# Gate items 0 to 3 moved in TensorE's order, and seven transfers held until items are scored

## What was changed

TensorE's list has G0 between X1 and U1, G1 behind Q1, and R5 behind both; G2 and G3 stand one step earlier among Y5, Z4 and Z5. ScalarE's and VectorE's lists are adapted to that. SyncE waits for four scored items before it starts the last image, and for 5, 7, 9, 11, 13 and 14 scored items before six of the late weights (w1 and w2 of layers 0, 1 and 2). No arithmetic is changed.

```diff
-        FRONT_PE = ("R0 Y0 R1 Z0 Y1 Z1 F0 R2 Y2 X0 R3 U0 Y3 Z2 Z3 F1 Q0 R4 Y4 X1 R5 U1 Q1 G0 Y5 G1 Z4 G2 Z5 G3 F2 G4 S0 "
+        FRONT_PE = ("R0 Y0 R1 Z0 Y1 Z1 F0 R2 Y2 X0 R3 U0 Y3 Z2 Z3 F1 Q0 R4 Y4 X1 G0 U1 Q1 G1 R5 G2 Y5 Z4 G3 Z5 F2 G4 S0 "
...
-        FRONT_ACT = ("yc0 rc1 zc0 yc1 zc1 sq0 rc2 yc2 xc0 rc3 yc3 zc2 zc3 sq1 rc4 g0 xc1 yc4 g1 g2 g3 yc5 g4 g5 sq2 g6 "
+        FRONT_ACT = ("yc0 rc1 zc0 yc1 zc1 sq0 rc2 yc2 xc0 rc3 yc3 zc2 zc3 sq1 rc4 g0 xc1 yc4 g1 g2 g3 g4 yc5 g5 g6 sq2 "
...
-        FRONT_DVE = ("rc0 centre add0 red0 sc0 uc0 add1 red1 e0 d0 sc1 qs0 e3 e2 d1 d2 d3 rc5 uc1 qs1 d4 d5 zc4 zc5 d6 "
+        FRONT_DVE = ("rc0 centre add0 red0 sc0 uc0 add1 red1 e0 d0 sc1 qs0 e3 e2 d1 d2 d3 uc1 qs1 d4 rc5 d5 zc4 d6 zc5 "
...
+        LATE_AFTER_ITEM = {"w1_0": 4, "w2_0": 6, "w1_1": 8, "w2_1": 10, "w1_2": 12, "w2_2": 13}
...
                 if image_turn(u) > 1:
                     sp.wait_ge(s_rows, u - BUFFER_OF[:u][::-1].index(buffer))
+                if u == UN - 1:
+                    sp.wait_ge(s_score, 4)
                 sp.dma_start(IMAGE_BUFFERS[buffer][0:112, :], a["x"][:, u, :]).then_inc(s_img[buffer], 16)
...
             for name in late:
+                if name in LATE_AFTER_ITEM:
+                    sp.wait_ge(s_score, LATE_AFTER_ITEM[name] + 1)
                 sp.dma_start(w[name][:], a[name]).then_inc(s_late, 16)
```

## The computation

```python
# tokenizer
maps = wavedec2_maps(imgs, 2)
proc = [jax.image.resize(m, (B, 8, 8), method='bilinear') for m in maps]
feat = jnp.stack(proc, axis=1).reshape(B, 7, 64).transpose(0, 2, 1)
h = feat @ W + b
...
# first attention, on emb = layernorm(h): l is the image (64 of them), b the token
u = jnp.einsum('lbe,fe->lbf', emb, w1)
q = jnp.einsum('lbe,fe->lbf', emb, w2)
c = jnp.einsum('lbe,fe->lbf', jnp.cumsum(emb, axis=0), w3) + b3
gate = jax.nn.sigmoid(u[None, :, :, :] + (q + c)[:, None, :, :])
scores = jnp.einsum('tibe,e->tib', gate, w0)
scores = scores * causal[:, :, None]
out = jnp.einsum('tib,ibe->tbe', scores, emb)
...
# then the experts of layer 0 and layers 1 to 3
```

## Baseline

| | kernel before |
|---|---|
| median time | 300.87 us |
| lowest and highest | 300.74 and 303.7 us |
| profiled execution, its own time | 298.36 us |
| span of the slowest core (core 7) in it | 296.6 us |
| PE busy | 237.1 us (80%) |
| DVE busy | 193.7 us (65%) |
| ACT busy | 159.7 us (54%) |
| POOL busy | 98.8 us (33%) |
| bytes moved | 21.78 MB |
| mean granted clock, core 7 | 0.861 |

### Its profile

How to read it: one execution, slowest core, us unless ns; L and a number is a source line. 1 busy time by engine, 2 the same in 40 slices (tenths; PEclk the granted TensorE clock), 3 DMA queues, 4 the chain that set the end, 5 groups by cost and what they waited for, 6 DMA issues and landing times.

```text
span 296.6 us, 7248 instructions; the slowest of 8 cores (290.5 to 296.6 us)
## 1 busy us (share of the span) xinstructions
PE 237.1 (80%) x2794; PEld 175.6 (59%) x2794; DVE 193.7 (65%) x593; ACT 159.7 (54%) x267; POOL 98.8 (33%) x104
## 2 busy tenths in 40 slices
PE   0265997929999888889986994768689999999893
PEld 0022534526675554546885882657468977888892
DVE  0013039617989989995776488788666745857984
ACT  2012226716899889996555454427255653544551
POOL 7001003614788879963700023021143000200010
PEclk9987599957999999999855798575558999999999
DMA  6999999999220100104022000000000000000000
GB/s 125 263 241 259 241 257 253 241 201 320 52 66 4 37 2 4 35 2 144 11 62 78 0 1 2 1 0 2 0 1 0 2 1 2 1 2 0 2 6 13
DMA packets 11537, 21.78 MB, mean 73 GB/s; under 512 B 7264, under 2 KB 8560, under 8 KB 10352
## 3 DMA queue, kind: packets, MB, share of 16 engines
q1 hardware_dynamic: 11216, 21.27, 28.6%
q10 hardware_dynamic: 288, 0.07, 0.1%
HBM read 19.88 MB, written 0.39 MB: 68 GB/s over the span
## 4 chain that ended last, share of the span: by engine, by line
PE 43%; DVE 21%; DMA 15%; issue 10%; ACT 7%; POOL 3%; SPq 1%; POOLq 0%; DVEq 0%; ACTq 0%
DMA IMAGES<-in_x 15%; PE PS L1321 10%; PE PS L1310 5%; PE PS L1001 5%; DVE BIG L946 3%; ACT XT L980 2%; ACT BIG L980 2%; DVE HO L1364 2%; PE PS L776 2%; DVE XT L946 2%; PE PS L1044 1%; PE PS L1470 1%; DVE BIG L418 1%; PE PS L828 1%; PE PS L1817 1%
## 5 line engine op out<-in xcount | busy, mean ns | idle before, releaser
L1321 PE MATMUL PS<-p_w,BIG 128*128 128x128 f32 x352 | 57.8, 301 | 2.5 <-ACT BIG L1339 1.2
L1339 ACT ACTIVATE BIG<-PS,p_b 128x256 f32<-128x256 f32 x88 | 40.2, 474 | 31.4 <-PE PS L1310 18.6
L1321 PEld LDWEIGHTS PS<-p_w,BIG 128*128 128x128 f32 x352 | 48.9, 207 | 9.1 <-ACT BIG L1339 4.3
L1310 PE MATMUL PS<-XS,WSPLIT 128*128 128x256 f32 x176 | 40.4, 342 | 2.3 <-DVE XS L481 2.1
L980 ACT ACTIVATE BIG<-BIG 128x1408 f32<-128x1408 f32 (+3 forms) x22 | 34.3, 1595 | 3.5 <-POOL BIG L946 2.0
L980 ACT ACTIVATE XT<-XT 128x1408 f32<-128x1408 f32 (+3 forms) x22 | 34.3, 1592 | 1.4 <-POOL XT L946 0.9
L946 POOL TENSOR_TENSOR BIG<-p_w,WORK 128x640 f32<-128x640 f32 (+3 forms) x20 | 29.6, 1496 | 7.6 <-PE PS L1001 6.1
L1310 PEld LDWEIGHTS PS<-XS,WSPLIT 128*128 128x128 f32 x176 | 29.0, 221 | 4.1 <-DVE XS L481 2.2
L946 DVE TENSOR_TENSOR XT<-p_w,PS 128x1024 f32<-128x1024 f32 (+4 forms) x29 | 29.9, 1065 | 0.7 <-PE PS L1001 0.7
L776 PE MATMUL PS<-IMAGES,p_rowmap 112*32 112x448 f32 x112 | 15.7, 691 | 17.7 <-DMA IMAGES<-in_x 17.7
L355 POOL TENSOR_TENSOR SMALL<-MV,HALFPOW 128x2 f32<-128x2 f32 x10 | 7.0, 701 | 63.5 <-DVE MV L344 63.5
(11 more groups left out here) (259 smaller groups left out, 408.0 us busy)
## 6 DMA issues: line engine op xcount, KB each, us to landing
IMAGES<-in_x SPq DMA_DIRECT2D x7, 1568.0 KB, 21.4
p_w<-in_w SPq DMA_DIRECT2D x2, 1024.0 KB, 4.9
XT<-in_x SPq DMA_DIRECT2D x1, 1568.0 KB, 27.0
p_w<-in_w SPq DMA_DIRECT2D x2, 544.0 KB, 4.6
LNB<-XA SPq DMA_DIRECT2D x32, 32.0 KB, 6.6
p_w<-in_w SPq DMA_DIRECT2D x3, 256.0 KB, 4.6
p_w<-in_w SPq DMA_DIRECT2D x1, 512.0 KB, 6.9
p_w<-in_w SPq DMA_DIRECT2D x1, 288.0 KB, 6.4
```

Of the source, the lines that this page charges most:

```text
L1310: ins = nc.tensor.matmul(PS[:, ZBANKS[k % 3], 0:2 * GC], w1_part(n, low, c), XS[:, g, :], start=low == 0, stop=low == 1)
L1321: ins = nc.tensor.matmul(PS[:, YBANKS[Y_OF[k] % 2], block(j, P)], HB[:, k % 3, block(TI * (j % 2) + j // 2, P)], down_weights(n, c), start ...
L1339: nc.scalar.activation(HB[:, k % 3, :], PS[:, ZBANKS[k % 3], 0:2 * GC], GELU[n], bias=w[f"b1_{n}"][:, c:c + 1]).then_inc(s_hact, 1)
```

## Timing with the edit

Change in run time: -1.1%.

The change made the kernel faster by 1.1%. The fast runs stand at 0.9887 of those of the kernel before, with a 95% interval of 0.9843 to 0.993, so the gain is between 2.1 and 4.7 us. The median of four runs is 297.85 us (295.07 to 299.15).

What follows compares the result with a forecast made beforehand. It took TensorE, held up by data movement, to set the pace where the change acts. Its terms, -6.5 - 2.5 - 1 + 4 = -6, or -5.5 with some lost to a lower clock, gave 295.4 us, likely 290.0 to 301.0.

Steps and rivals of the forecast that it cites:

- The reading of the gap: TensorE's 6.52 us standstill from 58.71 us, without a semaphore, is its instructions arriving late behind the last image, issued at 45.73 us.
- The first term: With the last image and six weights held until gate items are scored, most of TensorE's stop goes: -6.5 us.
- The clock term: In the 9 us after the gap the granted clock is 0.72; at 1.00 another 2.5 us would be saved.
- The order term: G0, moved ahead of R5, fills the 1.18 us in which TensorE waited for image 5: -1 us.
- The allowance of 4 us: Held image and weights still come between later items, instructions can queue behind each, and images 5 and 6 load during G0-G3: +4.
- The prediction's rival: TensorE uses up instructions earlier, stands again behind the held-back image: about 303 us; slower by over 1% got chance 0.07.

## Review

### Why the prediction was right in its direction and where it failed

**The main cause.** The kernel became faster because the last image, and the moved keys that stand behind it in SyncE's list, are no longer transferred while TensorE needs the next part of its program. With only the image's wait added to the kernel before, TensorE's stops without a semaphore (pieces over 1 us, mean sum of eight cores) fell from 5.7 to 1.6 us, the stretch from X1 (the sums of the second quarter) to the last of the 44 scored gate items from 88.9 to 84.1 us, and the time to 0.9885 of before (0.9831 to 0.9938). With only the six weights' waits it was 0.9994, and with only the new order 1.0008.

**The reading of the gap: right.** The prediction took TensorE's 6.5 us without a semaphore for instructions that arrive late behind the last image. The stop lies at one point of the instruction stream on all eight cores, in full length (4.9 to 6.5 us) on seven of them; on the eighth it is 2.1 us long there, and a second one of 2.1 us follows later. The late instructions can be seen: a 16 KB packet on the instruction queue q8 begins to move 1.8 to 3.5 us after the stop has begun on those seven cores, and TensorE goes on 1.3 to 2.3 us after it has moved. With the image held the same packet begins to move 0.2 to 1.4 us ahead of the stop, which then lasts 0.9 to 2.1 us. The wait on that one transfer also held the sixteen small transfers of the moved keys behind it, so which share of the delay is the image's and which the keys' stays open. The six weights have none: with only them held the stops are 6.0 us. The burst itself was not young when this image was issued: by the page of the profile the DMA engines are over 90% busy from about 7 us on.

**The first term, the stop of 6.5 us saved: too large.** It was read from the slowest core. The stops fell from 5.7 to 1.4 us in a mean core, which is 4.3 us. With the old order and the image held, a stop stays at the same place (1.15 us on core 1) even with the DMA engines idle.

**The clock term, 2.5 us saved by a clock that no longer falls: mis-sized, and only in part earned.** The clock did fall with the stop, to 0.50 for 6.8 us or more on seven of eight cores. With only the image's wait added it stays at 1.00 in this stage on all eight. From the first matmul behind the stop to the sums of the third quarter the kernel before takes 9.6 us on seven cores and the kernel with the image's wait 8.1 us on seven, so the higher clock is worth about 1.5 us there; 0.8 us of it are lost again in a mean core up to the sums of the fourth quarter (24.7 against 25.4 us). In the change as it stands the clock still falls to 0.50, for 3.4 to 6.8 us, on seven of eight cores.

**The order term, 1 us saved: the step that failed.** The prediction said that G0 (the scoring of the first gate item), moved ahead of R5 (the row maps of image 5), fills TensorE's wait of 1.18 us for that image. It does, but the new order puts U1, Q1 and G1 ahead of R5 as well, so R5 starts some 5 us later, and others wait for it: GpSimd's running sum is written into the buffer that R5 reads, and starts 10.6 instead of 5.1 us after X1. ScalarE, behind GpSimd's half of item 4, idles for 5.4 instead of 0.6 us on average. The stretch is 86.5 us with the new order and both holds, 84.3 us with the old order and both holds, and 84.1 us with the new order but R5 right behind G0. So the late R5, with what moved beside it, costs 2.1 to 2.4 us instead of saving 1. It took about half of what the held image gave.

**The allowance of 4 us for what the held transfers bring: too large.** Stops of 1.4 us remain, already counted above; the last image lands 7 us or more before R7, its row maps, starts, and the weights are not needed before the items are done. With the image held, the old order gives 84.3 us with the weights' holds and 84.1 us without.

**The sum.** Forecast: -6.5 - 2.5 - 1 + 4 = -6, or -5.5. Measured in the stretch: -4.6 for the holds and +2.1 for the order, -2.4 us in all (88.87 to 86.45 us); in time 1.1% of 301 us, 3.4 us, whose interval of 2.1 to 4.7 us holds the 2.4. The median of 297.85 us is 2.5 us above the forecast 295.4 us and inside the range. That the time came within 2.5 us of the forecast is in part luck: two savings and the allowance against them were all put too large, and the order term had the wrong sign. The gain came from one part of the change, and the forecast expected it from two. The prediction's rival, that TensorE uses up its instructions earlier and stops while images 5 and 6 load, is there in part, as a stop of 1.2 to 2.1 us on seven cores in G1; a second stop behind the held image did not come, and the gain was not undone.

### What to carry to other kernels

Where an engine stands still with no semaphore to wait for, at the same point of its program on every core and while the DMA engines are full, ask the profile for the packets of the instruction queue around the stop, and look for a large transfer that could start later; one wait on the right transfer, which held what stood behind it too, gave all of the gain here. Before a step is moved back to fill a short wait, list who waits for it on the other engines, those that read its result and those that write into the buffer it reads: here 1.2 us of idle TensorE were filled at the price of 5 us of idle time on GpSimd and ScalarE, and 2.1 us of the whole. In a fixed list of transfers, one hold also holds all that stands behind it, so further holds there may do nothing.

### What the runs showed of the hardware

TensorE's instructions come in packets of 16,384 bytes, which the profile counts on the same 16 DMA engines as the loads, and a packet can be late. Counted from TensorE's 699th instruction record, 256 ahead of the one at which it stops in Z5, the packet begins to move after 4.0 to 5.9 us on seven cores of the kernel before (DMA share 0.98 to 1.19 on core 1) and after 0.8 to 2.0 us on all eight with the image held. The packet itself takes 0.9 to 1.5 us.

The stop doesn't vanish when the DMA engines are idle: 1.15 us on core 1 with a DMA share of 0.00 in 59 to 61 us, against 6.26 us with a share of 0.98 to 1.19, at the same matmul. With the new order and no hold the same total of 5.7 us came in two pieces: they stand 254 instructions apart by the trace. So moving steps moves work across these places, but not the places.

The granted clock fell late: on core 1 of the kernel before TensorE stood still from about 57 us, the clock was still 1.00 in 59 to 61 us, and it was 0.50 in 63 to 67 us, when the work was back. In the change a stop of 2.05 us on core 1 was followed by a clock of 0.57 in 55 to 59 us, with TensorE busy in all of it; with the image held and the old order, a stop of 1.15 us on that core was followed by no fall.
